# State-space stage: the scaled inputs of the block states on ScalarE instead of VectorE

## The diff under test

VectorE's `weighted` keeps only the product with `dt_t`. ScalarE gets `state_inputs(ch)`: it waits until VectorE's product of the chunk is done and `dts` is there, then scales the transposed chunk by the column of `dts` for each block and head, six operations of 128x64 for each chunk. It runs after ScalarE's other work of the loop step; for the last three chunks it stands behind the loop. TensorE waits for the new semaphore before it overwrites a transpose bank and before it forms the block states.

```diff
+                def state_inputs(ch):
+                    act.wait_ge(xdt_done, XC * b + ch + 1)
+                    act.wait_ge(dve_step, DVE_MAMBA * b + DTS_READY)
+                    for tb in range(TB - 1):
+                        for hh in range(2):
+                            i = tb * HEADS_M + 2 * ch + hh
+                            ins = A(state[:, tb, ch * P + hh * HD:ch * P + (hh + 1) * HD],
+                                    XB[ch % 2][:, tb * P + hh * HD:tb * P + (hh + 1) * HD], ACT.Copy, scale=dts[:, i:i + 1])
+                    ins.then_inc(state_scaled, 1)
 
                 for q, ch in enumerate(CONV_ORDER):
                     first_tap(q, ch)
...
                         A(cb[:, tb, :], BC[tb % 2][:, 320:448], ACT.Copy).then_inc(bc_copied, 1)
+                    if q >= 5:
+                        state_inputs(q - 5)
                 z_silu(PAIRS - 1)
                 conv_silu(N_CONV - 1, CONV_ORDER[-1])
+                for ch in range(N_CONV - 5, XC):
+                    state_inputs(ch)
                 gate(mamba_pair(b, 2), 0)
...
                 def weighted(ch):
 
                     dve.wait_ge(x_transposed, XC * b + ch + 1)
-                    for dst, n, factor in ((state, TB - 1, dts), (xdt, TB, dt_t)):
-                        out = dst[:, :, ch * P:(ch + 1) * P].rearrange("p a (h d) -> p a h d", h=2)
-                        ins = V.tensor_tensor(out, by_token(XB[ch % 2][:], n, ch), of_heads(factor, n, ch), ALU.mult)
-                        if factor is dt_t:
-                            ins.then_inc(xdt_done, 1)
-                        else:
-                            step.inc(ins)
+                    out = xdt[:, :, ch * P:(ch + 1) * P].rearrange("p a (h d) -> p a h d", h=2)
+                    V.tensor_tensor(out, by_token(XB[ch % 2][:], TB, ch), of_heads(dt_t, TB, ch), ALU.mult).then_inc(xdt_done, 1)
...
                     if ch >= 2:
                         pe.wait_ge(xdt_done, XC * b + ch - 1)
+                        pe.wait_ge(state_scaled, XC * b + ch - 1)
...
-                pe.wait_ge(xdt_done, XC * b + 4)
+                pe.wait_ge(state_scaled, XC * b + 4)
                 block_state(0, 0)
                 block_state(0, 1)
                 to_tokens(7)
                 pe.wait_ge(xdt_done, XC * (b + 1))
+                pe.wait_ge(state_scaled, XC * (b + 1))
```

More of the change, by code:

```diff
@@ L276, in network @@
         x_transposed, xdt_done, bc_done, bc_copied = sem("x_transposed"), sem("xdt_done"), sem("bc_done"), sem("bc_copied")
+        state_scaled = sem("state_scaled")
         s_done, state_done = sem("s_done"), sem("state_done")
@@ L371, in network @@
         N_MASKS = 10 + 5 + 4
-        DVE_MAMBA = 67
+        DVE_MAMBA, DTS_READY = 59, 26
         SETUP_STEPS = 23
@@ L1543, in _ @@
                         step.inc(V.tensor_tensor(dts[:], w2e[:], dt_t[:], ALU.mult))
+                        assert step.n == DTS_READY, step.n
                         dve.wait_ge(ct_hi, b + 1)
```

## What the kernel has to compute

```python
dt    = softplus(zxbcdt[..., -NHEADS:] + dt_bias)
xBC   = silu(conv_b + sum(conv_w[:, k] * xp[:, k:k + l, :] for k in range(4)))
dA_cs = cumsum(dt * A)                                   # inside a chunk
xdt   = xc * dtc[..., None]
CB = einsum('bclgn,bcsgn->bcgls', Cc, Bc)
Y_diag = einsum('bcgls,bgHcls,bcsgHp->bclgHp', CB, Lmat, xdt)
decay_states = exp(dA_cs[..., -1:] - dA_cs)
states = einsum('bcsgn,bgHcs,bcsgHp->bcgHpn', Bc, decay_states, xdt)
# scan over the chunks: st = st * chunk_decay + states
Y_off = einsum('bclgn,bcgHpn,bgHcl->bclgHp', Cc, prev, exp(dA_cs))
y = (Y_diag + Y_off + x * D_skip) * silu(z)              # then RMS norm and output projection
```

## Baseline

| | before |
|---|---|
| time, median of 3 runs | 2569.09 us (2567.92 to 2571.05) |
| profiled execution: its time / its span | 2577.34 us / 2575.3 us |
| TensorE matmul busy | 2291.5 us (89%) |
| VectorE busy | 1884.0 us (73%), 2875 instructions |
| ScalarE busy | 945.0 us (37%), 1956 instructions |
| GpSimd busy | 691.1 us (27%) |
| granted TensorE clock, mean | 0.966 of full speed |

### Its profile

How to read it: one execution, slowest core, us unless ns; L and a number is a source line. 1 busy time by engine, 2 the same in 40 slices (tenths; PEclk the granted TensorE clock), 3 DMA queues, 4 the chain that set the end, 5 groups by cost and what they waited for, 6 DMA issues and landing times.

```text
span 2575.3 us, 34002 instructions
## 1 busy us (share of the span) xinstructions
PE 2291.5 (89%) x10551; PEld 1703.2 (66%) x10568; DVE 1884.0 (73%) x2875; ACT 945.0 (37%) x1956; POOL 691.1 (27%) x545
## 2 busy tenths in 40 slices
PE   0789979989898799989977999999999997999998
PEld 0344444443455578777666888888888876788886
DVE  8988898989986766666544668768777775666665
ACT  3243342442432232333334344444444443322222
POOL 5434434334341444334331012112212210000000
PEclk9999999999998899999988999999999998999999
DMA  5001001001023332343251000010000101000001
GB/s 206 17 33 33 33 16 49 16 23 43 25 90 129 135 119 69 114 155 120 78 181 34 1 33 17 17 37 21 17 29 19 59 16 50 25 25 24 24 12 65
DMA packets 50502, 142.19 MB, mean 55 GB/s; under 512 B 4768, under 2 KB 4768, under 8 KB 46064
## 3 DMA queue, kind: packets, MB, share of 16 engines
q1 hardware_dynamic: 31872, 89.89, 9.8%
q10 hardware_dynamic: 12864, 32.81, 3.5%
q0 software_dynamic: 5680, 18.62, 2.3%
HBM read 106.95 MB, written 34.34 MB: 55 GB/s over the span
## 4 chain that ended last, share of the span: by engine, by line
PE 42%; issue 30%; POOL 10%; DVE 8%; POOLq 6%; ACT 3%; DMA 1%; ACTq 0%; another core or an unknown queue 0%; DVEq 0%; SPq 0%
PE bank L341 9%; PE bank L343 9%; PE bank L342 9%; PE bank L2347 3%; PE bank L2346 3%; PE bank L2348 3%; PE bank L2300 3%; POOLq L494 2%; POOL g_v L495 2%; POOL g_v L502 2%; POOLq L520 1%; POOLq L506 1%; POOLq L517 1%; POOL g_eu L501 1%; PE bank L2410 1%
## 5 line engine op out<-in xcount | busy, mean ns | idle before, releaser
L2175 PE MATMUL bank<-um,w_in 128*128 128x512 f32 x576 | 260.6, 606 | 7.9 <-DVE lm L1506 7.8
L2175 PEld LDWEIGHTS bank<-um,w_in 128*128 128x128 f32 x576 | 109.0, 195 | 137.7 <-issue 124.1
L341 PE MATMUL bank<-u_hi,aw_hi 128*128 (+1 forms) x384 | 158.3, 412 | 12.7 <-DVE u_lo L1916 8.8
L1135 ACT ACTIVATE probs<-bank,nmx 128x128 f32<-128x128 f32 (+3 forms) x256 | 131.8, 528 | 91.6 <-DVE nmx L1939 91.6
L1142 ACT ACTIVATE pt_hi<-bank 128x512 fp32r<-128x512 f32 (+1 forms) x192 | 94.0, 526 | 166.0 <-PE bank L2300 166.0
L343 PE MATMUL bank<-u_hi,aw_lo 128*128 (+1 forms) x384 | 151.7, 395 | 0.0
L342 PE MATMUL bank<-u_lo,aw_hi 128*128 (+1 forms) x384 | 151.5, 395 | 0.0
L449 DVE TENSOR_TENSOR_SCAN g_s<-decay,g_s 128x512 f32<-128x512 f32 x96 | 132.3, 1419 | 10.5 <-POOL g_v L495 10.5
L1954 DVE TENSOR_TENSOR pt_lo<-bank,pt_hi 128x512 fp32r<-128x512 f32 (+1 forms) x192 | 108.7, 593 | 41.5 <-ACT pt_hi L1142 41.3
L341 PE MATMUL bank<-u_hi,fw_hi 128*128 128x512 f32 x352 | 136.9, 389 | 0.0
L342 PE MATMUL bank<-u_lo,fw_hi 128*128 128x512 f32 x352 | 136.9, 389 | 0.0
(11 more groups left out here) (388 smaller groups left out, 6233.6 us busy)
## 6 DMA issues: line engine op xcount, KB each, us to landing
m_stage<-in_moe SPq DMA_DIRECT2D x21, 1024.0 KB, 5.5
y_slot<-m_o ACTq DMA_DIRECT2D x39, 256.0 KB, 2.6
g_v<-in_fT SPq DMA_DIRECT2D x18, 512.0 KB, 3.2
gates<-g_v SPq DMA_DIRECT2D x18, 512.0 KB, 2.8
f_stage<-in_ffn SPq DMA_DIRECT2D x11, 768.0 KB, 4.3
u_g<-gates SPq DMA_DIRECT2D x8, 1024.0 KB, 10.5
aw_in<-in_att SPq DMA_DIRECT2D x4, 1280.0 KB
w_in<-in_w_in ACTq DMA_DIRECT2D x1, 4640.0 KB, 16.8
```

Of the source, the lines that this page charges most:

```text
L341: nc.tensor.matmul(out, hi_w, hi_x, start=start, stop=False)
L1135: A(probs[:, h % 2, PR_AT[qb]:PR_AT[qb] + w], S_[bk][:, c0:c0 + w], ACT.Exp, bias=nmx[:, h % 2, qb:qb + 1], scale=SCALE, accum_out=rsum[:, ...
L2175: mm = M(dst[:], w_in[:, k, c0:c0 + P], um[:, k, :], start=(k == 0), stop=(k == KC - 1))
```

## Timing with the edit

The edit cost 1.4% of the run time.

The changed kernel takes 2605.39 us (median of 4 runs, 2602.61 to 2610.06), the kernel before 2570.05 us in the same comparison: 1.4% slower, ratio 1.0141 with a 95% interval of 1.0127 to 1.0156. The prediction's direction held; 2591 us and the upper bound of 2602 us were too low. The measured loss is 35 us where 22 were forecast.

What follows compares the result with a forecast made beforehand. VectorE was taken to pace the second half of each sequence's convolution loop. Stalls net of saved products plus the loop's end gave about 5.5 us per sequence, 22 us in all: 2591 us predicted, range 2579 to 2602.

Steps and rivals of the forecast that it cites:

- The stalls: Second half of the convolution loop: VectorE stalls 2.0 to 2.6 us at each of three steps, 4.5 to 6.4 us per sequence net.
- The price of the six scalings: ScalarE's six added operations per chunk, ahead of the next first tap: 1.0 to 1.6 us.
- the 0.2 us for two handovers: Part of each stall in the loop, beside scalings and first tap: about 0.2 us for two handovers, the author's estimate.
- The saved products there roughly pay for it; I add 0 to 1.5 us.: Loop's end: block states also wait for ScalarE's last six operations; saved products roughly offset this, adding 0 to 1.5 us per sequence.
- I see nothing that gives it back.: Phases after the loop start from the block states; nothing there was seen to recover the loss of 22 us in all.
- The rival: Convolution loop: other VectorE queue work covers the stalls, saving 14 us in full, 2555 us; faster by over 0.2% had chance 0.05.

## Looking back

### Why the prediction was right in its direction and too low in its size

- **Main cause of the loss.** ScalarE's scalings (six for each chunk) stand in its queue between VectorE's product of a chunk and the first tap that VectorE needs next, so at three steps of each sequence VectorE waits 2.08 us where it had not waited. With the scalings of the first four chunks moved behind the first tap and nothing else altered, 23 of the lost 35 us came back (2605.4 to 2582.3 us). In all, a sequence grew by 10.0 us: 5.0 are these stalls, 3.0 are TensorE at a lower clock behind its own waits, 2.2 are the longer chain at the loop's end.
- **The stalls: mechanism and size right.** The prediction put a stall at 2.0 to 2.6 us and, less the 0.45 us saved, 4.5 to 6.4 us per sequence for three steps. The trace shows 2.08 us each and 1.60 + 1.70 + 1.70 = 5.0 us. The price of the six scalings, bounded by a pair of copies and a run of exponentials at 1.0 to 1.6 us, measured 1.34 us, with the first tap starting after 1.20 us. Only the 0.2 us for two handovers, an estimate without a row, was too much: they took 0.03 and 0.04 us, and 1.20 + 0.81 for the first tap + 0.07 is the stall of 2.08 us.
- By the Trainium skill's page "ScalarE: Activation LUTs", section "What ACT_TABLE_LOAD costs", an operation with one per-partition operand takes 280 ns + 0.833 ns per element; an estimate from that page is 333 ns for 64 elements. The trace agrees for the single record, 328 ns in the median; what counted for the chain was the distance of the starts, 0.20 us.
- **The step that failed: "The saved products there roughly pay for it; I add 0 to 1.5 us."** The loop's end cost 5.1 us more per sequence (14.63 to 19.76 us from the last convolution chunk to the first masked head pair). The prediction followed the chain of VectorE, ScalarE and TensorE there, but it left TensorE's work at its old price and let the saved products pay for the chain. TensorE waited 2.46, 4.37 and 2.25 us for ScalarE, its granted clock fell to between 0.64 and 0.83 over these stretches, and the last four block states took 5.37 instead of 3.70 us. With TensorE kept busy through these waits, by products that nobody reads, the clock stayed at 1.00, and 12.7 us of the whole came back (2592.7 us), 3.0 us per sequence at this place. The other 2.2 us are the chain itself: VectorE waited 4.0 us more there, and the saved products paid 1.9 of them, not all. That alone is above the term's upper bound of 1.5 us.
- The Trainium skill's page "TensorE: Matmul & The Clock Gate", section "What's actually happening", gives the engine two states, 1.2 and 2.4 GHz. The trace agrees: one product of the block states takes 0.59 us at the upper level and up to 1.19 us in the stretches with the lower.
- **Stalls and clock are not independent.** With the last four chunks given back to VectorE, so that only the stalls were left, a sequence still took 6.8 us more than before, not 5.0: the stalls take away TensorE's lead, TensorE waits, its clock falls, and the loop's end takes 1.5 us more although its work is as before. With the stalls removed and only the end left it was 3.5 us. 6.8 + 3.5 = 10.3 against 10.0 measured for both.
- **"I see nothing that gives it back."** In the stage nothing did: 40.4 us later into the expert stage. The whole kernel lost only 35.3 us. Between the start of the expert stage and the first product of the last stage, the same program in all kernels, the six profiled executions took between 1340.3 and 1351.1 us, that of the kernel before the longest (it took 2577.3 us in all, 7 more than the kernel's median). That scatter covers the 5 us; whether any of it is a true give-back stays open.
- **The rival** was that the stalls are covered and the removed products come off in full, 2555 us. VectorE's busy time did fall by 14.7 us, but the stalls were not covered: VectorE has nothing to do between its product and the next taps, as the prediction said. Only with the first tap ahead of the scalings did two steps of each sequence become shorter, 7.80 instead of 8.26 us. The best arrangement tried, half of the chunks moved and the first tap ahead, took 2566.8 us (0.9987 of the kernel before, 0.9977 to 0.9997) with the stage's length unchanged.

### What to carry to other kernels

Before moving work from a busy engine to an idle one, write down what stands next in the idle engine's queue: if the busy engine waits for that entry, the moved work and its handover become a stall of the busy engine, however idle the other is (here 2.08 us for 0.45 us saved). The Trainium skill's page "Perfetto Trace Analysis", section "Optimizing Scalar/DVE Operations", says that with VectorE saturated, offloading work to ScalarE may make sense. No run here shows it paying: VectorE was busy for 30.78 of 32 us in this loop, and the kernel was 1.4% slower with the work in one place of the queue, and the stage level with half the work in another place. When a forecast adds waits to TensorE, price its work after them at half clock as well as at full clock; here that was 3 of 10 us per sequence.

### What the runs showed of the hardware that was not expected

- The length of TensorE's wait alone does not tell whether its clock falls. In the kernel with only the stalls the granted clock was 1.00 from 341 to 344 us, with one wait of 2.46 us, and 0.50 from 345 us on; two block states then took 3.01 us instead of 1.91. In the kernel with the first tap ahead of the scalings, waits of 2.20 and 2.25 us at this place were followed by four block states in 5.35 us instead of 3.70. In the kernel before, waits of 2.41 and 1.25 us left the clock at 1.00. What decides is not shown here.
- 32 products of 128x512 in bf16 that nobody reads, about 7.4 us of TensorE's time per sequence, made the changed kernel 12.7 us faster: they ran inside waits, and the granted clock stayed at 1.00.
- ScalarE's scalings of 128x64 with a per-partition factor start 0.20 us apart though each record is 0.33 us long; a sum of record lengths would have priced six of them at 2.0 instead of 1.34 us.
